# A patch-embedding, selective-scan and expert kernel: order of the start-up, and down weights read in place

### What does this kernel compute?

```python
h = einsum('bnp,dp->bnd', patches, W) + pos_embed[:, :249]          # 16 x 249 x 128
y = layernorm(h)
for i in range(2):
    dt = softplus(y @ Wdt[i] + bdt[i])
    Bm, Cm = y @ WB[i] + bB[i], y @ WC[i] + bC[i]                     # 16 states
    s = linear_scan(exp(dt[..., None] * A[i]), (dt * y)[..., None] * Bm[:, :, None, :])
    y = relu(einsum('bldn,bln->bld', s, Cm) + D_skip[i] * y) @ Wlin[i] + blin[i]
h = h + y @ Wdec + bdec
xf = layernorm(h)
vals, idx = top_k(softmax(xf @ Wr + br), 2)
out = h + sum(val * (relu(xf @ W1[e] + b1[e]) @ W2[e] + b2[e]) for e, val in the token's two)
```

### What was edited?

Start-up: the token rows of tile 0 are loaded on ScalarE's queue first, and those of the other seven tiles by GpSimd once the identity and the positions have landed. The positions are loaded once and added by VectorE, where TensorE added them by a matmul with the identity and ScalarE copied the sum out; for later tiles the second half of the position tile is filled by a copy in SBUF. The 15 parameter transfers become five that the projections need, then the two expert weights, then ten others. The work of tile 1 is moved behind more of the work of tile 0. The high halves of dx are placed on ScalarE's queue, and one low half is placed after the second spread copy. Short matmuls without a reader (`keep_busy`) stand between the first steps of TensorE. Expert stage: VectorE no longer copies an expert's down weights and bias (128 x 640) into a buffer; TensorE and VectorE each read them in place, by a register that each loads.

```diff
--- before.py
+++ after.py
@@ -145,8 +145,7 @@
         xT = lay(hT, 0, 128)
         ysb = lay(hT, 256, CHANNELS)
         up_w = lay(hc_all, 0, UP)
-        down_w = lay(hc_all, 2 * UP, DOWN)
-        hid = [v.rearrange("p (f m) -> p f m", f=FCH) for v in lay(hc_all, 2 * (UP + DOWN), FCH * 128)]
+        hid = [v.rearrange("p (f m) -> p f m", f=FCH) for v in lay(hc_all, 2 * UP, FCH * 128)]
 
         yb = moe_all[0:CHUNK, 0:TILES * TOP * CHUNKS * CHANNELS].rearrange("p (t j k d) -> p t j k d", t=TILES, j=TOP, k=CHUNKS)
 
@@ -176,6 +175,7 @@
 
 
         param_in, tok_in, moe_in = sem("param_in"), sem("tok_in"), sem("moe_in")
+        wtok_in, project_in, rest_in, order_set = sem("wtok_in"), sem("project_in"), sem("rest_in"), sem("order_set")
         embed_in, centre_set = sem("embed_in"), sem("centre_set")
         consts = sem("consts")
         steps_kept, rep_dx = sem("steps_kept"), sem("rep_dx")
@@ -203,7 +203,7 @@
         t_step, t_cols, t_rows, t_ready = (sem(n) for n in ("t_step", "t_cols", "t_rows", "t_ready"))
         xg_in = [sem(f"xg_in{b}") for b in range(4)]
         goes_set = sem("goes_set")
-        turned, xT_ready, goes_ready, up_copied, down_copied = (sem(n) for n in ("turned", "xT_ready", "goes_ready", "up_copied", "down_copied"))
+        turned, xT_ready, goes_ready, up_copied = (sem(n) for n in ("turned", "xT_ready", "goes_ready", "up_copied"))
         up_done, relu_a, relu_v, down_done, y_ready = (sem(n) for n in ("up_done", "relu_a", "relu_v", "down_done", "y_ready"))
         stored = [sem(f"stored{b}") for b in range(2)]
         yb_in = [sem(f"yb_in{t}") for t in range(TILES)]
@@ -297,27 +297,26 @@
 
         POOL_TILES = [1, 4]
         DVE_TILES = [t for t in range(TILES) if t not in POOL_TILES]
-        PARAM_DMAS = 15
-        CONSTS = 4 + 3 + 3 + LAYERS * 3
+        PROJECT_DMAS, PARAM_DMAS = 5, 10
+        CONSTS = 4 + 3 + 1 + LAYERS * 3
         SPARES = 16 * (BLOCKS - FEWEST + 1)
 
         @block.sync
         def _(sp):
-            for dst, src in ((wtok[:], w_tok), (ident[:], eye), (pos2[:, 0, :], pos), (pos2[:, 1, :], pos)):
+            sp.dma_start(wtok[:], w_tok).then_inc(wtok_in, 16)
+            for dst, src in ((ident[:], eye), (pos2[:, 0, :], pos)):
                 sp.dma_start(dst, src).then_inc(embed_in, 16)
-            for dst, src in ((wdt[:], w_dt), (vec[:], vecs), (wb16[:], w_b), (wc16[:], w_c),
-                             (acol[:], a_cols), (spread_in[:], spread),
-                             (gath[:], gather), (wlin[:], w_lin), (wdec[:], w_dec), (before_in[:], before),
+            for dst, src in ((vec[:], vecs), (wdt[:], w_dt), (wb16[:], w_b), (wc16[:], w_c), (spread_in[:], spread)):
+                sp.dma_start(dst, src).then_inc(project_in, 16)
+            sp.dma_start(up_all[:], w_up).then_inc(moe_in, 16)
+            sp.dma_start(down_all[:], w_down).then_inc(moe_in, 16)
+            for dst, src in ((acol[:], a_cols), (gath[:], gather), (wlin[:], w_lin), (wdec[:], w_dec), (before_in[:], before),
                              (wr[:], w_r), (brr[:], b_r), (sml[:], small), (plc[:, 0, :], places[:, 0, :]), (plc[:, 1, :], places[:, 1, :])):
                 sp.dma_start(dst, src).then_inc(param_in, 16)
-            sp.dma_start(up_all[:], w_up).then_inc(moe_in, 16)
-            sp.dma_start(down_all[:], w_down).then_inc(moe_in, 16)
 
             sp.wait_ge(pad_set, 3)
             for k in range(BLOCKS - FEWEST):
                 sp.dma_start(queue[SPARE + 128 * k:SPARE + 128 * k + 128, :], padding[:]).then_inc(spare_in, 16)
-
-
             unused = results.rearrange("(a r) d -> a (r d)", r=CHUNKS * CHUNK)[:, TOK * CHANNELS:]
             sp.dma_start(unused, no_rows).then_inc(spare_in, 16)
 
@@ -352,12 +351,16 @@
                 sp.dma_start(S_dx[par][0:64, 1, :].bitcast(f32), dx_lo[64:128, :].bitcast(f32)).then_inc(s_in[1], 16)
 
             keep_steps(0, 0)
-            place_dx(0, 0)
+            sp.wait_ge(dxlo_done, 1)
+            sp.dma_start(S_dx[0][64:128, 0, :].bitcast(f32), dx_lo[0:64, :].bitcast(f32)).then_inc(s_in[0], 16)
+            sp.wait_ge(steps_kept, 16)
 
             def slot(h, layer, after, project, embed, route=(None,) * 4):
                 par = parity_of(h, layer)
                 for i in range(GROUPS):
                     spread_steps(h, par, i)
+                    if early(h, 1) and i == 1:
+                        sp.dma_start(S_dx[0][0:64, 1, :].bitcast(f32), dx_lo[64:128, :].bitcast(f32)).then_inc(s_in[1], 16)
                     if project and i == 12:
                         keep_steps(project[0], 1 - par)
                 if project:
@@ -418,8 +421,9 @@
 
         @block.gpsimd
         def _(pool):
-            pool.dma_start(rows[0:STRIDE, :, :], x_rows[:, :, 0:LENGTH]).then_inc(tok_in, 16)
-            pool.dma_start(rows[STRIDE:PATCH, :, :], x_rows[:, :, 1:LENGTH + 1]).then_inc(tok_in, 16)
+            pool.wait_ge(embed_in, 16 * 2)
+            pool.dma_start(rows[0:STRIDE, PER_TILE:, :], x_rows[:, PER_TILE:, 0:LENGTH]).then_inc(rest_in, 16)
+            pool.dma_start(rows[STRIDE:PATCH, PER_TILE:, :], x_rows[:, PER_TILE:, 1:LENGTH + 1]).then_inc(rest_in, 16)
 
             def scatter(t, j, k):
 
@@ -510,6 +514,8 @@
 
         @block.scalar
         def _(act):
+            act.dma_start(rows[0:STRIDE, 0:PER_TILE, :], x_rows[:, 0:PER_TILE, 0:LENGTH]).then_inc(tok_in, 16)
+            act.dma_start(rows[STRIDE:PATCH, 0:PER_TILE, :], x_rows[:, 0:PER_TILE, 1:LENGTH + 1]).then_inc(tok_in, 16)
             nc.scalar.preload_act_table_set("natural_log_exp_and_others")
 
             def z_rows(x, layer):
@@ -635,24 +641,27 @@
                     act.wait_ge(scattered, 128 * t)
                 nc.scalar.copy(seats[:], seat_f[:]).then_inc(r_seats, 1)
 
-            h_rows(0)
             centred(0)
             squared(0)
-            h_rows(1, POST)
-            act.wait_ge(param_in, 16 * PARAM_DMAS)
+            act.wait_ge(project_in, 16 * PROJECT_DMAS)
             log_variance(0)
             inverse_std(0)
             z_rows(0, 0)
-            centred(1, POST)
-            squared(1)
-            b_rows(0, 0, 0)
             z_abs(0)
             z_exp(0)
             z_log(0)
+            b_rows(0, 0, 0)
+            centred(1, POST)
+            high_dx(0)
+            act.wait_ge(hi_done, 1)
+            for half in range(2):
+                act.dma_start(S_dx[0][64 * half:64 * half + 64, half, :].bitcast(f32),
+                              dx_hi[64 * half:64 * half + 64, :].bitcast(f32)).then_inc(s_in[half], 16)
+            squared(1)
             c_rows(0, 0, 0)
-            high_dx(0)
             log_variance(1, POST)
             inverse_std(1, POST)
+            act.wait_ge(param_in, 16 * PARAM_DMAS)
 
             def slot(h, layer, after, project, embed, route=(None,) * 4):
                 at = place(h, layer)
@@ -804,17 +813,24 @@
             nc.vector.memset(h_s[:, TOK:CHUNKS * CHUNK], 0.0).then_inc(consts, 1)
             nc.vector.memset(xn[:, TOK:CHUNKS * CHUNK], 0.0).then_inc(consts, 1)
             nc.vector.memset(onesb[:], 1.0).then_inc(consts, 1)
-            dve.wait_ge(embed_in, 16 * 4)
+            dve.wait_ge(embed_in, 16 * 2)
             nc.vector.tensor_scalar(cen_w[:], ident[:], 1.0 / CHANNELS, None, ALU.subtract).then_inc(centre_set, 1)
-            dve.wait_ge(param_in, 16 * PARAM_DMAS)
-            nc.vector.tensor_copy(beforeb[:], before_in[:]).then_inc(consts, 1)
-            nc.vector.tensor_copy(fill[:], region).then_inc(consts, 1)
-            nc.vector.tensor_copy(spreadr[:], spread_in[:]).then_inc(consts, 1)
+
+            def embedded(t, k=PRE):
+                dve.wait_ge(tok_done, t + 1)
+                nc.vector.tensor_tensor(tile_of(hT, t).rearrange("p (b t) -> p b t", b=PER_TILE),
+                                        bank(k).rearrange("p (b t) -> p b t", b=PER_TILE),
+                                        pos2[:, 0:1, :].to_broadcast([128, PER_TILE, LENGTH]), ALU.add).then_inc(h_done, 1)
+
+            embedded(0)
+            nc.vector.tensor_copy(pos2[:, 1, :], pos2[:, 0, :]).then_inc(order_set, 1)
+            dve.wait_ge(project_in, 16 * PROJECT_DMAS)
             for l in range(LAYERS):
                 nc.vector.tensor_scalar(dskip[:, l, :], ident[:], dsk(l), None, ALU.mult).then_inc(consts, 1)
                 for wide, narrow in ((wb, wb16), (wc, wc16)):
                     nc.vector.tensor_copy(wide[:, l, :, :],
                                           narrow[:, l, :].unsqueeze(2).to_broadcast([128, STATES, GCH])).then_inc(consts, 1)
+            nc.vector.tensor_copy(spreadr[:], spread_in[:]).then_inc(consts, 1)
 
             def normal(t, h, k=PRE):
                 dve.wait_ge(rstd_done, t + 1)
@@ -925,9 +941,13 @@
             STEPS = 18
 
             normal(0, None)
+            embedded(1, POST)
             step(0)
             step_times_y(0, 0)
             low_dx(0)
+            dve.wait_ge(param_in, 16 * PARAM_DMAS)
```

(58 more changed lines are left out.)

### What does the profiler show before the change?

The page is one execution under the profiler, slowest core; times in us unless marked ns, Lnnn a source line. Parts: engine busy times, 40 slices in busy tenths (PEclk is TensorE's granted clock), DMA queues, the critical chain, the costliest instruction groups (busy, mean ns, idle before and its releaser), DMA issues. The chain is left out here.

```text
span 741.0 us, 12082 instructions
## 1 busy us (share of the span) xinstructions
PE 533.5 (72%) x2590; PEld 285.3 (38%) x2590; DVE 610.1 (82%) x1215; ACT 402.8 (54%) x818; POOL 497.9 (67%) x424
## 2 busy tenths in 40 slices
PE   3575854986878678788686686658569886999920
PEld 0121221223233223323232322213258876999920
DVE  2188999899999999999999999599837664676748
ACT  1553753766566566676476555445256554666610
POOL 0037667566599789778869957686855666677753
PEclk9965986899698997797799778768779999999965
DMA  9676674964866757658478496357022222222235
GB/s 245 208 190 146 169 187 104 234 163 123 207 145 181 189 135 217 144 142 215 125 194 195 117 234 155 81 135 182 20 49 59 69 67 65 68 60 59 63 138 208
DMA packets 70624, 105.38 MB, mean 142 GB/s; under 512 B 13849, under 2 KB 64926, under 8 KB 70336
## 3 DMA queue, kind: packets, MB, share of 16 engines
q1 hardware_dynamic: 60672, 91.53, 48.5%
q0 software_dynamic: 7616, 9.31, 4.5%
q10 hardware_dynamic: 2304, 4.20, 1.5%
HBM read 81.28 MB, written 15.98 MB: 131 GB/s over the span
## 5 line engine op out<-in xcount | busy, mean ns | idle before, releaser
L455 POOL TENSOR_TENSOR hc_all<-state_all,C 128x996 f32<-128x996 f32 x128 | 272.1, 2127 | 149.5 <-DVE state_all L959 106.3
L959 DVE TENSOR_TENSOR_SCAN state_all<-decay,psum 128x498 f32<-128x498 f32 x256 | 300.6, 1177 | 2.1 <-ACT decay L664 1.5
L664 ACT ACTIVATE decay<-spreadt,acol 128x496 f32<-128x496 f32 x256 | 178.5, 705 | 128.9 <-DMA spreadt<-steps 85.9
L1307 PE MATMUL psum<-S_dx,spreadr 128*128 128x498 f32 x256 | 164.1, 657 | 97.7 <-DMA S_dx<-dx_lo 53.2
L938 DVE TENSOR_TENSOR psum<-psum,B 128x498 f32<-128x498 f32 x256 | 168.5, 663 | 23.0 <-PE psum L1307 22.5
L1307 PEld LDWEIGHTS psum<-S_dx,spreadr 128*128 128x128 f32 x256 | 55.6, 222 | 237.4 <-DVE state_all L959 127.9
L434 POOL DMA_INDIRECT queue<-staged,seats x64 | 83.7, 1307 | 24.3 <-issue 15.6
L482 POOL DMA_INDIRECT results<-hT,goes_now x70 | 70.2, 1003 | 43.8 <-issue 23.6
L1223 PE MATMUL psum<-hc_all,gath 128*32 128x498 f32 x512 | 87.7, 768 | 14.6 <-POOL hc_all L455 14.5
L1386 PE MATMUL psum<-hc_all 128*128 128x128 f32 x560 | 76.9, 281 | 13.6 <-DVE hc_all L1067 13.2
L1377 PE MATMUL psum<-hT,hc_all 128*128 128x128 f32 x560 | 78.5, 285 | 0.9 <-ACT hT L732 0.9
(11 more groups left out here) (171 smaller groups left out, 645.8 us busy)
## 6 DMA issues: line engine op xcount, KB each, us to landing
spreadt<-steps SPq DMA_DIRECT2D x256, 249.0 KB, 5.5
xg<-queue SPq DMA_DIRECT2D x70, 64.5 KB, 1.9
steps<-dt SPq DMA_DIRECT2D x16, 249.0 KB, 2.7
S_dx<-dx_hi SPq DMA_DIRECT2D x32, 124.5 KB, 2.3
S_dx<-dx_lo SPq DMA_DIRECT2D x32, 124.5 KB, 2.3
moe_all<-w_down SPq DMA_DIRECT2D x1, 2560.0 KB, 15.8
moe_all<-w_up SPq DMA_DIRECT2D x1, 2064.0 KB, 8.7
moe_all<-results SPq DMA_DIRECT2D x8, 256.0 KB, 6.6
```

What stands on the lines that cost most here:

```text
L455: nc.gpsimd.tensor_tensor(hc_all[:, (i % 8) * TOK:(i % 8 + 2) * TOK].rearrange("p (g n) -> p g n", g=2), state_all[:, i % 4:i % 4 + 2, :], ...
L664: nc.scalar.activation(decay[i % 4][:, :, 1:LENGTH], spreadt[i % AHEAD][:, :, 1:LENGTH], ACT.Exp, scale=acol[:, layer, group(i):group(i) + ...
L959: nc.vector.tensor_tensor_scan(state[i % 4], decay[i % 4][:].rearrange("p b t -> p (b t)"), bank(DX + i % 4), 0.0, ALU.mult, ALU.add).then ...
L1307: nc.tensor.matmul(bank(DX + i % 4), spreadr[:, g % 8, :], S_dx[par][:, g // 8, :], start=True, stop=True).then_inc(rep_dx, 1)
```

### How fast was the old version?

| | before |
|---|---|
| median of 3 runs | 743.51 us (741.09 to 749.25) |
| the profiled execution: time | 742.85 us |
| the profiled execution: span | 741.0 us |
| granted TensorE clock, mean | 0.844 |
| VectorE busy | 610.1 us (82%) |
| TensorE busy | 533.5 us (72%) |
| GpSimd busy | 497.9 us (67%) |
| ScalarE busy | 402.8 us (54%) |

### What did the forecast say?

It took tile 0's chain to bound the start, and TensorE's up and down matmuls (later blocks) and GpSimd's stores (earlier blocks) the expert stage. Sum: 743.5 - 8.5 + 1 = 736 us, range 724 to 746.

### What happened to the run time?

New time over old: 0.9946, so faster.

| | before | after |
|---|---|---|
| median of 20 runs | 744.46 us (740.63 to 751.0) | 741.36 us (736.47 to 745.79) |
| ratio, 95% interval | | 0.9946 (0.9925 to 0.9968) |
| the profiled execution: time, span | 742.85, 741.0 us | 742.0, 740.2 us |
| granted TensorE clock, mean | 0.844 | 0.824 |
| VectorE busy | 610.1 us | 577.4 us |

The account below looks back on a forecast made before the run.

Parts of the forecast that it names:

- a start 8.5 us shorter: Start-up: first decay at 31 to 32 us instead of 40.09, a gain of 8 to 9 us, counted as 8.5.
- an expert stage 1 us longer: Expert stage: 2 us gained from VectorE's dropped copy, 3 us lost to TensorE's register load, 1 us net loss.
- dt of tile 0 near 19 us: Start-up: dt of tile 0 expected near 19 us, 13 to 14 us sooner than its leaving at 32.72.
- SyncE's queue drains at 27 to 28 us: Start-up: the expert weights stand before dt's transfer, so SyncE's queue drains at 27 to 28 us, as before.
- About 4 us from there to the first decay: Start-up: dt's trip and first spread copy take 7.4 us at most, about 4 us of it after SyncE's queue drains.
- the forecast of 31 to 32 us for the first decay: Start-up: first decay at 31 to 32 us, from the queue drain plus about 4 us; a gain of 8 to 9 us.
- The scan slots hand a gain on to the end: Scan: the VectorE-bound slots pass the start's gain of 8 to 9 us on to the end.
- Expert stage, 2 us of gain for the copy: Expert stage: VectorE loses a 504 ns copy per block; TensorE idled only 12.9 us before down matmuls, so 2 us gained.
- Expert stage, 3 us lost to TensorE's register load: Expert stage: TensorE's new register load costs 8 us if a quarter of 70 show, nothing if hidden; 3 us counted.
- The strongest way to slower: Expert stage: each of 70 blocks pays 0.44 us on TensorE, 31 us, giving 765 us; slower had chance 0.12.

### Why was the prediction wrong?

It forecast 736 us, 7.5 us less than before, as a start 8.5 us shorter and an expert stage 1 us longer. The time became 741.36 us: inside the range, but with 3.1 us of gain by the medians (4 by the ratio) where 7.5 was forecast. Both terms were off. The start gave nothing measurable at the end (with the new start alone the ratio was 0.9998), and the expert stage became 3 to 4 us shorter, not 1 us longer. The two errors point in opposite directions, so that the time is as near as it is owes much to luck.

**The main cause.** The 4.6 MB of expert weights were put ahead of what tile 0 and tile 1 still needed, and the new start waits for them twice at nearly the same moment: TensorE and VectorE for the rows of the other tiles until 26.7 us, and SyncE, which must issue dt, until 28.7. The old start met neither wait, as its rows were issued ahead of the weights and its dt was ready only at 32.7 us, when the weights had landed. With the change the first decay began at 38.98 us against 40.09, a gain of 1.1 us; with the weights loaded beside later slots, and nothing else changed, it began at 26.88 us and the kernel took 731.98 us, ratio 0.9832 to before, where the changed kernel has 0.9946. The gain that there is comes, as far as the profiles show, from the expert stage, 2.8 us shorter in them (161.6 us against 164.4).

**dt of tile 0 near 19 us: missed, it was ready at 30.1.** Its arithmetic was forecast rightly: the last input of dt is ready at 16.9 us. But TensorE's and VectorE's programs have tile 1's embedding ahead of the rest of tile 0, and that waits for the rows of the other tiles. The second of their two transfers took 20.9 us to land beside the weights and 8.6 us without them. The prediction said that tile 1's work was out of the way; one step of it was not.

**SyncE's queue drains at 27 to 28 us: held.** The weights landed at 27.6 us and SyncE had issued its start-up by 28.7.

**About 4 us from there to the first decay: this is the step that failed.** It took part of the trip of dt, 7.4 us in the kernel before, to pass while the weights still moved. SyncE cannot issue it then: in the changed kernel two transfers of 2 KB held SyncE for 8.6 us. With tile 1's steps moved behind all of tile 0's, dt was ready at 18.2 us, left at 29.05, and the first decay came at 37.69: 37.69 - 29.05 = 8.6 us, the whole trip, on top of the queue and not inside it. That kernel took 740.95 us, ratio 0.9962. So even without the missed wait for rows the forecast of 31 to 32 us for the first decay would have been 6 us early. The trip was slower too, as its write to HBM took 4.7 us and 2.3 before. Of the 7.5 us by which the changed kernel's 38.98 is later than 31.5, SyncE's drain has 1.2 (28.7 for 27.5), the wait for dt behind it 1.4 (30.1), and the trip 4.9 (8.9 for 4).

**The scan slots hand a gain on to the end: held, for a large gain.** With the weights beside later slots the first scan was 12.7 us sooner than in the changed kernel; 2.6 us went back in the two slots that carried the weights, and the end was 9.4 us sooner by the medians (8.5 by the ratios, from four runs). In the other kernels with a new start, gains of 1 to 5 us at the first scan could not be told from the noise at the end.

**Expert stage, 2 us of gain for the copy: right in kind, somewhat low.** With VectorE's copies the stage took 164.4 us in the kernel before and 165.8 us with the new start alone; without them it took 161.6 us in the changed kernel and 161.7 us with the expert part alone. That is 2.7 to 4.2 us. The three kernels with other orders of the start, all without the copies, took 161.6 or 161.7 us as well. TensorE's idle time before the down matmuls fell by 3.5 us (12.9 to 9.4) over 540 to 700 us.

**Expert stage, 3 us lost to TensorE's register load: wrong, nothing is seen of it.** In TensorE's program the load stands behind the up matmuls of the next block, and the idle time before the down matmuls fell; that the load hides behind those matmuls is read from this order, as no kernel without them was run. The strongest way to slower, 0.44 us for each of 70 blocks, did not come. VectorE's own load, now ahead of a wait for stores, no longer shows as a gap either.

**What stays open.** The new start alone measured 0.9998 (0.9977 to 1.0018), the expert part alone 0.9983 (0.9963 to 1.0002), both together 0.9946 (0.9925 to 0.9968). The product of the two, 0.998, is short of the whole by 0.35%, about as much as the intervals allow for. From the first scan to the last the slots took 485.6 us in the profile before, 487.6 after, 489.4 with the expert part alone and 491.1 with the start alone, whose profiled execution was the slowest of its twelve, so single profiles cannot settle a difference of 2 us at the end. That the two parts help each other was not shown. Nor was a start tried that leaves the weights where they are and takes only dt out of their way, by issuing it on another engine's queue or ahead of the padding and the places; how much of the 12 us it would win is open. What stops SyncE is open too: DMA engines that are full are not enough, by the kernel before.

### What carries over to other kernels?

Before a small transfer on the critical path is counted as short, look at what its issuing engine has issued before it and at how many bytes all queues have in flight: large loads that nobody needs for hundreds of microseconds belong behind it in time, since another queue removed the hold only in part (3.8 us of 12.1 here). A chain that is made to run earlier can run into transfers that the old one came too late to meet. When work of a later tile is moved "behind", check on every engine's program that no wait of the later tile stands ahead of an instruction of the first. The 35 us of VectorE's copies, which only fed TensorE, gave 3 to 4 us when they were removed, near the 3.5 us of idle time that TensorE lost.

### What did the runs show of the hardware?

SyncE could be held for long while the 4.6 MB of weights moved: two 2 KB transfers took 8.55 us to issue behind them, and seven of 64.5 KB took 15.72 us when the weights stood in GpSimd's queue and 3.34 us when they were away. But the same seven took 3.28 us in the kernel before, at once behind both weights and at a DMA share of 1.16, so full DMA engines alone do not do it.

The Trainium skill ("DMA: Bandwidth & Descriptors", section "Issuing engines are not separate DMA queues") says that DMAs of any issuing engine end up on the same 16 DMA engines and interleave there. The runs agree: with the weights moved to GpSimd's queue the first decay came only 3.8 us sooner, with the weights away from the start 12.1 us sooner. The same section calls the sequencer's time to issue usually small beside the transfer; here it was not, by the 8.55 and 15.72 us above, and the measurement decides.

The centring matmul of tile 0 (498 columns, two passes) took 2.03 us in the kernel before and 1.07 us after the change, where short matmuls without a reader and the token matmul run ahead of it. These short matmuls do not ensure that. In the kernel with the weights in GpSimd's queue, and in two others with the same program up to there, the centring matmul took 2.00 us. The lines before, after, and with the weights in GpSimd's queue:

```profile
16.61 2.03 PE L1165 MATMUL psum<-hT,cen_w 128*128 128x498 f32 x2 [0.66 <-ACT hT L556]
```

```profile
6.45 1.07 PE L1180 MATMUL psum<-hT,cen_w 128*128 128x498 f32 x2 [0.44 <-DVE hT L821]
```

```profile
6.79 2.00 PE L1180 MATMUL psum<-hT,cen_w 128*128 128x498 f32 x2
```

The profile gives a granted clock of 1.00, the 2.4 GHz level, in all three places, so in the first microseconds durations tell more than that column. In the changed kernel the gain did not last: TensorE stood idle from 10.4 us, the granted clock read 0.50, the 1.2 GHz level, from 12 us, and the projection of dt took 2.00 us where the kernel before needed 1.07. The windows of the changed kernel (start:end us, length, then for each engine busy us and count, the granted clock, the DMA share and GB/s):

```profile
10.00:11.00 1.00, 0.39 (x4) 0.19 (x2) 0.05 (x1) 0.93 (x2) 0.00 (x0) 1.00 1.07 288
11.00:12.00 1.00, 0.00 (x0) 0.00 (x0) 0.67 (x1) 0.29 (x1) 0.00 (x0) 0.98 0.99 256
12.00:13.00 1.00, 0.85 (x1) 0.50 (x2) 0.00 (x1) 0.00 (x0) 0.00 (x0) 0.50 1.17 302
```

The Trainium skill ("TensorE: Matmul & The Clock Gate", section "What's actually happening") says that the throttled state is the default and that activity releases it. The durations agree with that in part: the first matmuls of every kernel here ran at the longer durations (2.00 us for the token matmul before, and 2.03 for the centring behind it), and the centring matmul took 1.07 us after the change. But the same short matmuls ahead of it did not bring the shorter duration in each execution.
